# An attention loop run by twos of steps, with scores from one fp32 matmul per 64-row tile

## The chip, the cores and the metric

One core of a Trainium2 chip (trn2) runs the whole program. The metric is the device time of one execution in microseconds (us). The engines are TensorE (PE, with its weight loads shown as PEld), VectorE (DVE), ScalarE (ACT), GpSimd (POOL) and SyncE (SP), which issues the DMAs. Each engine runs its own list of instructions in order, and semaphores make one engine wait for another.

## What is computed

The reference is one transformer block on x (16 batches of 64 rows, width 512) with a context of 16 x 256 rows. Three parts follow each other, each added to x: a cross attention with 16 heads of 32, a gated cumulative mixing with a swiglu feed forward, and a routed spline layer. The change is in the first part, and in the last instructions of the third:

```python
q = _qdq(x) @ _qdq(wq).T + bq            # x: layer-normed
kv = cond @ wkv.T + bkv                  # keys and values of the context
attn = softmax(einsum('bnhd,bmhd->bhnm', q, k) / sqrt(32), axis=-1)
o = einsum('bhnm,bmhd->bnhd', attn, v)
out = _qdq(o) @ _qdq(wp).T + bp
...
out = zeros_like(xf).at[arange(N)[:, None], tok_dims].set(delta)   # spline rows
return x + out
```

## The kernel before, in words

**Steps.** The attention runs over 64 steps u: batch b = u // 4 and group g = u % 4 of four heads (128 of the 512 columns of q and k). Eight steps make one tile t of 128 rows of x (two batches). A step computes the scores of its four heads (64 rows of two heads at a time on the 128 partitions, `scores`, L575), their maxima (`maximum`, L989), the exponentials with their sums (`exponentials`, L791), the transposed weights (L632) and their copy to SBUF (`turned_weights`, L800), and the product with the values (L647). The same step projects one group of keys of the next batch (`project_k`, L550) and a half of a row tile of its values (`project_v`, L563).

**Parts of numbers.** Most matmuls take fp32r operands, split in a high and a low part, and multiply three of the four products (`split3`, L147). The scores do so too: each 64-row tile is three matmuls of 256 columns, low queries by high keys, high by low, high by high, and the two tiles lie in the two halves of the PE's rows. So ACT writes `k_h` (`key_hi`, L702) and `qd_h` (`queries_high`, L719), and the low parts come from DVE (`key_lo`, L867) and from POOL or, for the first two batches, from DVE (`queries_low`, L468 and L937). `qd` is the query spread so that two heads lie on separate row quarters.

**Who waits for whom.** PE's order in a step is: scores of u, transposes of u - 1, values of u - 2, keys and values of the next batch, and then whatever belongs to this step of the tile (L653 to L690: `spread`, `turn_x` at step 2, `project_q` at step 3, `turn_outputs` at step 7, `project_outputs` at step 0). Scores of u wait for the exponentials of u - 1, since they write the same two banks `ps_s`. A projected group of keys has one bank, `ps_k`, and the next group waits for `key_lo` of the one before. ACT's order in a step is: copy of the turned weights, exponentials, key, value, and then `query`, `split_ctx`, `queries_high` and other work that belongs to some steps. DVE's order is: maximum, `query`, `key_lo`, and then a share of other work: codes of the output weight (`WP_STEPS`, steps 4 to 13), the normalisation of x, quantising of outputs.

**Start and end.** `spread(0)` at u = 0 (L529) needs `diag`, which DVE writes after its `queries_low(1)` (L1049). The last batch has no projections beside it, and takes its scores alternately from `ps_s` and `ps_kv`. At the end of the program DVE writes the spline rows and sums of tiles 0 to 3 (L1827), ACT the rows of 4 and 5 (L1699, eight instructions a tile), POOL the rows and sums of 6 and 7 (L1632), and SP stores each tile.

Of the kernel before, what the change touches and what calls it, by code (L numbers as in the profile page):

```python
# [20 lines left out]
P = 128  # L21
# [20 lines left out]
def block_program(nc, a, out):  # L42
# [182 lines left out]
    diag = sb(pa, "diag", [P, KC, P])  # L225
# [30 lines left out]
    k_h = sb(pa, "k_h", [P, 2, G, M], F32R)  # L256
    k_l = sb(pa, "k_l", [P, 2, G, M], F32R)
# [3 lines left out]
    qd_h = sb(pa, "qd_h", [P, 2, G, 2, P], F32R)  # L261
    qd_l = sb(pa, "qd_l", [P, 2, G, 2, P], F32R)
    nmax = sb(pa, "nmax", [P, 2, 2])
# [3 lines left out]
    pT = sb(pa, "pT", [P, 2, 2, 2 * P])  # L267
# [39 lines left out]
    s_khi = sem("s_khi")  # L307
    s_klo = sem("s_klo")
# [6 lines left out]
    s_qh = sem("s_qh")  # L315
# [32 lines left out]
    def key_bank(b, g):  # L348
        return ps_pt[:].rearrange("p c i n -> p (c i n)")[:, 0:M] if b == 0 and g % 2 else ps_k[:, 0:M]

    def score_banks(u):
        return (ps_kv if u > LAST and (u - LAST) % 2 else ps_s)[:, :, 0:M]
# [73 lines left out]
    def attention_gpsimd(pool):  # L426
# [41 lines left out]
        def queries_low(b):  # L468
            pool.wait_ge(s_qh, 4 * (b + 1))
            for j in range(4):  # L470
                r = slice(32 * j, 32 * j + 32)
                c = slice(N * (j % 2), N * (j % 2) + N)
                pool.tensor_tensor(qd_l[r, b % 2, :, j // 2, c], q_f[r, :, b % 2 * N:(b % 2 + 1) * N],  # L473
                                   f32(qd_h[r, b % 2, :, j // 2, c]), ALU.subtract).then_inc(s_qd, 1)
            pool.wait_ge(s_qd, 4 * (b + 1))

# [5 lines left out]
        pool.memset(f32(qd_h[:]), 0.0).then_inc(s_qz, 1)  # L482
        pool.memset(f32(qd_l[:]), 0.0).then_inc(s_qz, 1)
        pool.wait_ge(s_qz, 2)
# [12 lines left out]
        for b in range(B):  # L497
# [3 lines left out]
            if 1 <= b < B - 1:  # L501
                queries_low(b + 1)
# [13 lines left out]
    def attention_tensor(pe):  # L516
# [33 lines left out]
        def project_k(b, g):  # L550

            pe.wait_ge(s_csplit, b + 1)
            if b == 0 and g >= 2:
                pe.wait_ge(s_klo, g - 1)
            elif b >= 1:
                pe.wait_ge(s_klo, G * b + g)
# [18 lines left out]
        def scores(u):  # L575
            b, g = u // G, u % G
            pe.wait_ge(s_klo, u + 1)
            pe.wait_ge(s_qd, 4 * (b + 1))
            if u == LAST + 1:
                pe.wait_ge(s_klo, U)  # L580
                pe.wait_ge(s_vsb, 2 * B)
            elif u > LAST + 1:
                pe.wait_ge(s_exp, 2 * u - 2)
            elif u >= 1:
# [32 lines left out]
        for u in range(U + 2):  # L617
            b, g, t, step = u // G, u % G, u // 8, u % 8
            if u <= LAST:
                scores(u)  # L620
            if LAST <= u < U - 1:
                scores(u + 1)
            if 1 <= u <= U:

                pe.wait_ge(s_exp, 2 * u)
                if u >= 2:
                    pe.wait_ge(s_ptc, u - 1)
                else:
                    pe.wait_ge(s_klo, G)
                for c in range(2):  # L630
                    for i in range(2):
                        ins = pe.transpose(ps_pt[:, c, i], probs[:, (u - 1) % 3, i, c * P:(c + 1) * P], ident[:])  # L632
                ins.then_inc(s_pt, 1)
            if u >= 2:

                b1, g1 = (u - 2) // G, (u - 2) % G
                pe.wait_ge(s_ptc, u - 1)
                pe.wait_ge(s_vsb, 2 * b1 + 2)
                if g1 == 0 and b1 >= 2:
                    pe.wait_ge(s_on, b1 - 1)  # L640
                for i in range(2):
                    for c in range(2):
                        for j in range(2):
                            r = slice(j * N, (j + 1) * N)
                            q = slice(i * P + j * N, i * P + (j + 1) * N)
                            w = slice(g1 * P + (2 * i + j) * DH, g1 * P + (2 * i + j + 1) * DH)
                            ins = pe.matmul(ps_o[b1 % 2][r, w], pT[:, u % 2, c, q], v_sb[:, b1 % 2, c, w],  # L647
                                            start=(c == 0), stop=(c == 1))
                ins.then_inc(s_pv, 1)
            if u < U and b + 1 < B:  # L650
                project_k(b + 1, g)
                project_v(b + 1, g // 2, g % 2)
# [39 lines left out]
    def attention_scalar(act):  # L692
# [26 lines left out]
        def queries_high(b):  # L719
# [3 lines left out]
            for j in range(4):  # L723
                r = slice(32 * j, 32 * j + 32)
                c = slice(N * (j % 2), N * (j % 2) + N)
                nc.scalar.activation(qd_h[r, b % 2, :, j // 2, c], q_f[r, :, b % 2 * N:(b % 2 + 1) * N],  # L726
                                     ACT.Copy).then_inc(s_qh, 1)
# [45 lines left out]
        key_hi(0, 0)  # L773
        copy_x(0)
        key_hi(0, 1)
# [3 lines left out]
        key_hi(0, 2)  # L779
# [4 lines left out]
        key_hi(0, 3)  # L784
        value(0, 1)
        copy_q(3)
        act.wait_ge(s_qz, 2)
        query(0)
        queries_high(0)
        queries_high(1)  # L790
        def exponentials(v):  # L791
            act.wait_ge(s_max, v + 1)
            if v >= 3:
                act.wait_ge(s_pt, v - 2)
            for i in range(2):
                at = 2 * (v % G) + i
                nc.scalar.activation(probs[:, v % 3, i], score_banks(v)[:, i], ACT.Exp, bias=nmax[:, v % 2, i:i + 1],  # L797
                                     accum_out=sums[:, v // 8 % 2, v // G % 2, at:at + 1]).then_inc(s_exp, 1)

        def turned_weights(u):  # L800
            act.wait_ge(s_pt, u)
            if u >= 3:
                act.wait_ge(s_pv, u - 2)
            nc.scalar.activation(pT[:, (u - 1) % 2].rearrange("p c n -> p (c n)"),  # L804
                                 ps_pt[:].rearrange("p c i n -> p (c i n)"), ACT.Copy).then_inc(s_ptc, 1)
# [12 lines left out]
        for u in range(U):  # L818
            b, g, t, step = u // G, u % G, u // 8, u % 8
            if u >= 1:  # L820
                turned_weights(u)
            if step == 3 and t + 1 < T:
                copy_x(t + 1)
# [7 lines left out]
            if u <= LAST:  # L831
                exponentials(u)
            if u == 1:
                act.wait_ge(s_bc, 1)
                nc.scalar.activation(sign_bc[:], ps_m[:], ACT.Copy).then_inc(s_bcc, 1)
            if LAST <= u < U - 1:
                exponentials(u + 1)
            if b + 1 < B:
                key_hi(b + 1, g)
                if g % 2:  # L840
                    value(b + 1, g // 2)
# [4 lines left out]
            if g == 1 and 1 <= b < B - 1:  # L846
                queries_high(b + 1)
# [6 lines left out]
            if u == U - 1:  # L854
# [5 lines left out]
                norm(0)  # L860
        turned_weights(U)
# [4 lines left out]
    def attention_vector(v):  # L866
        def key_lo(b, g):  # L867
            v.wait_ge(s_khi, G * b + g + 1)
# [1174 lines left out]
```

## Time and profile before

| | |
|---|---|
| median of 3 runs | 822.33 us (821.64 to 822.33) |
| profiled execution, its own time | 822.77 us |
| its span, first to last instruction | 821.0 us |
| PE busy | 716.3 us (87%) |
| DVE, ACT, POOL busy | 528.2, 370.0, 364.2 us |
| mean granted clock of the PE | 0.942 of 2.4 GHz |
| attention, first scores to last product with values | 53.9 to 406.9 us of the span |
| cumulative mixing and feed forward | to about 775 us |
| spline layer | to 821.0 us |

A busy PE is not PE at its peak, since matmuls are pipelined and a recorded duration holds the way through the array; what the PE needs for a matmul is read from the distance between the starts of two that follow each other. Idle time of an engine is listed with the instruction that ended it.

### The profile page before, as it was taken

How to read it: one execution, taken by the hardware profiler on the slowest of the kernel's cores; microseconds unless marked ns; L12 is line 12 of the kernel's file. 1: busy time of each engine (PE TensorE's matmuls, PEld its weight loads, DVE VectorE, ACT ScalarE, POOL GpSimd, SP SyncE). 2: the span in 40 equal slices, each digit the busy share in tenths (PEclk: the TensorE clock that was granted, in tenths of full speed). 3: DMA queues.
4: the chain of work that ended last, by engine and by line, in shares of the span. 5: the costliest groups of instructions: out<-in, count | busy, mean ns of one | idle time of the engine just before them, and what ended most of it. 6: DMA issues, size and time to landing. Idle time of an engine off the chain costs nothing.

```text
span 821.0 us, 12635 instructions
## 1 busy us (share of the span) xinstructions
PE 716.3 (87%) x4746; PEld 574.0 (70%) x4746; DVE 528.2 (64%) x975; ACT 370.0 (45%) x812; POOL 364.2 (44%) x285
## 2 busy tenths in 40 slices
PE   0558887999999999999789998999999999999860
PEld 0447676787878777787577776788888788888630
DVE  6966677656565555545858777354434589666687
ACT  3543755656565656564635656312122233212231
POOL 6442478776767676422100004543534335355003
PEclk9978999999999999999579999999999999999955
DMA  9020000040000000000030002423232222310002
GB/s 346 7 103 26 1 28 27 26 181 27 27 26 28 26 27 28 1 2 1 28 128 0 1 1 74 146 81 115 78 115 77 92 79 99 116 39 1 1 1 103
DMA packets 11230, 47.49 MB, mean 58 GB/s; under 512 B 1889, under 2 KB 2209, under 8 KB 10657
## 3 DMA queue, kind: packets, MB, share of 16 engines
q1 hardware_dynamic: 11168, 46.68, 16.2%
q8 instruction: 38, 0.62, 0.3%
q14 instruction: 24, 0.19, 0.1%
HBM read 44.58 MB, written 2.10 MB: 57 GB/s over the span
## 4 chain that ended last, share of the span: by engine, by line
PE 63%; DVE 25%; ACT 7%; issue 4%; POOL 1%; DMA 1%; DVEq 0%; ACTq 0%
PE ps_qkv L149 9%; PE ps_qkv L150 9%; PE ps_qkv L151 9%; PE ps_kv L149 5%; PE ps_kv L150 4%; PE ps_kv L151 4%; PE ps_pt L632 3%; PE ps_s L590 3%; PE ps_o L647 3%; ACT probs L797 3%; DVE nmax L994 2%; ACT k_h L704 1%; DVE k_l L869 1%; DVE stat L176 1%; DVE o_n L1085 1%
## 5 line engine op out<-in xcount | busy, mean ns | idle before, releaser
L1204 POOL TENSOR_TENSOR parts<-raw,parts 128x1536 fp32r<-128x1536 f32 (+1 forms) x38 | 116.7, 3077 | 164.8 <-ACT parts L1198 164.8
L149 PE MATMUL ps_kv<-parts 128*128 128x256 f32 (+1 forms) x376 | 130.8, 348 | 0.0
L150 PE MATMUL ps_kv<-parts 128*128 128x256 f32 (+1 forms) x376 | 123.7, 329 | 0.0
L151 PE MATMUL ps_kv<-parts 128*128 128x256 f32 (+1 forms) x376 | 122.5, 326 | 0.0
L149 PE MATMUL ps_qkv<-yT_h,parts 128*128 128x512 f32 x256 | 101.7, 397 | 3.7 <-POOL parts L1204 3.4
L151 PE MATMUL ps_qkv<-yT_h,parts 128*128 128x512 f32 x256 | 101.3, 396 | 0.0
L150 PE MATMUL ps_qkv<-yT_l,parts 128*128 128x512 f32 x256 | 101.3, 396 | 0.0
L869 DVE SCALAR_TENSOR_TENSOR k_l<-ps_kv,bk,k_h 128x256 fp32r<-128x256 f32 x62 | 30.0, 484 | 107.5 <-ACT k_h L704 107.3
L1671 ACT ACTIVATE xf<-ps_qkv 128x512 f32<-128x512 f32 x32 | 19.0, 595 | 148.8 <-PE ps_qkv L151 148.8
L1725 DVE TENSOR_TENSOR z<-ps_qkv,xf 128x512 f32<-128x512 f32 x32 | 22.1, 691 | 97.8 <-PE ps_qkv L151 95.6
L797 ACT ACTIVATE probs<-ps_s,nmax 128x256 f32<-128x256 f32 x124 | 57.5, 470 | 46.5 <-DVE nmax L994 45.8
L149 PEld LDWEIGHTS ps_kv<-parts 128*128 128x128 f32 x376 | 74.4, 198 | 5.7 <-issue 0.2
L151 PEld LDWEIGHTS ps_kv<-parts 128*128 128x128 f32 x376 | 74.3, 198 | 5.7
L150 PEld LDWEIGHTS ps_kv<-parts 128*128 128x128 f32 x376 | 74.8, 199 | 2.7
L473 POOL TENSOR_TENSOR qd_l<-q_f,qd_h 32x256 fp32r<-32x256 f32 x56 | 42.1, 751 | 61.4 <-ACT qd_h L726 58.1
L804 ACT ACTIVATE pT<-ps_pt 128x512 f32<-128x512 f32 x64 | 38.0, 594 | 66.0 <-PE ps_pt L632 65.7
L149 PEld LDWEIGHTS ps_qkv<-yT_h,parts 128*128 128x128 f32 x256 | 48.1, 188 | 16.0 <-POOL parts L1204 4.6
L151 PEld LDWEIGHTS ps_qkv<-yT_h,parts 128*128 128x128 f32 x256 | 48.1, 188 | 11.6
L150 PEld LDWEIGHTS ps_qkv<-yT_l,parts 128*128 128x128 f32 x256 | 48.1, 188 | 11.5
L1729 DVE CAST hid_h<-z 128x512 fp32r<-128x512 f32 x32 | 52.7, 1647 | 3.2 <-PE ps_y L151 2.1
L479 POOL TENSOR_TENSOR parts<-c_raw,parts 128x1024 fp32r<-128x1024 f32 x16 | 38.4, 2398 | 33.5 <-ACT parts L700 32.9
L994 DVE TENSOR_REDUCE nmax<-ps_s 128x2 f32<-128x512 f32 x62 | 42.8, 691 | 15.9 <-PE ps_s L590 13.8
(392 smaller groups left out, 1651.5 us busy)
## 6 DMA issues: line engine op xcount, KB each, us to landing
raw<-in_wffn SPq DMA_DIRECT2D x32, 768.0 KB, 4.2
c_raw<-in_ctxT SPq DMA_DIRECT2D x16, 512.0 KB, 3.4
raw<-in_wqkvT SPq DMA_DIRECT2D x1, 3072.0 KB, 12.0
raw<-in_wkvT SPq DMA_DIRECT2D x4, 512.0 KB, 8.4
out<-raw SPq DMA_DIRECT2D x8, 256.0 KB, 2.2
x_sb<-in_x SPq DMA_DIRECT2D x1, 1536.0 KB, 12.5
raw<-in_wq SPq DMA_DIRECT2D x1, 1024.0 KB, 6.5
raw<-in_wp SPq DMA_DIRECT2D x1, 1024.0 KB, 4.6
```

What stands on the lines that cost most here:

```text
L149: nc.tensor.matmul(out_ap, ll, rh, start=start, stop=False)
L150: nc.tensor.matmul(out_ap, lh, rl, start=False, stop=False)
L151: return nc.tensor.matmul(out_ap, lh, rh, start=False, stop=stop)
L473: pool.tensor_tensor(qd_l[r, b % 2, :, j // 2, c], q_f[r, :, b % 2 * N:(b % 2 + 1) * N], f32(qd_h[r, b % 2, :, j // 2, c]), ALU.subtract). ...
L479: pool.tensor_tensor(c_l[:, b % 2], c_raw[:, b % 2], f32(c_h[:, b % 2]), ALU.subtract).then_inc(s_csplit, 1)
L590: ins = pe.matmul(banks[:, i], q[r, b % 2, g, i], k[r, b % 2, g], start=(n == 0), stop=(n == 2))
L797: nc.scalar.activation(probs[:, v % 3, i], score_banks(v)[:, i], ACT.Exp, bias=nmax[:, v % 2, i:i + 1], accum_out=sums[:, v // 8 % 2, v // ...
L804: nc.scalar.activation(pT[:, (u - 1) % 2].rearrange("p c n -> p (c n)"), ps_pt[:].rearrange("p c i n -> p (c i n)"), ACT.Copy).then_inc(s_ ...
L869: v.scalar_tensor_tensor(k_l[:, b % 2, g], key_bank(b, g), bk[:, g:g + 1], f32(k_h[:, b % 2, g]), ALU.add, ALU.subtract).then_inc(s_klo, 1)
L994: v.tensor_reduce(nmax[:, u % 2], score_banks(u), X, ALU.max, negate=True).then_inc(s_max, 1)
L1204: ins = nc.gpsimd.tensor_tensor(f_l[:, n % NR, w], f_raw[:, n % NR, w], f32(f_h[:, n % NR, w]), ALU.subtract)
L1729: v.tensor_copy(hid_high(n), hid).then_inc(s_hidh, 1)
```

## The change

The loop takes two steps at a time: PE does the scores of u and u + 1, the transposes of u - 2 and u - 1, the values of u - 3 and u - 2, then two groups of keys. One `tensor_reduce` takes the maxima of two steps. The two turned tiles have two banks (`ps_pt` and `ps_k`), which they share with the projected keys, and `pT` has three buffers. The keys and queries are kept in fp32, without parts, and one fp32 matmul per 64-row tile makes the scores; `key_lo` on DVE and `queries_low` on POOL and DVE are gone. `value` moves ahead of the exponentials on ACT. `diag` lies in the buffer `near`. At the end of the program ACT writes the spline rows of tiles 4 to 7, and DVE adds all eight.

```diff
-    k_h = sb(pa, "k_h", [P, 2, G, M], F32R)
-    k_l = sb(pa, "k_l", [P, 2, G, M], F32R)
+    k_sb = sb(pa, "k_sb", [P, 2, G, M])
-    qd_h = sb(pa, "qd_h", [P, 2, G, 2, P], F32R)
-    qd_l = sb(pa, "qd_l", [P, 2, G, 2, P], F32R)
+    qd = sb(pa, "qd", [P, 2, G, 2, P])
...
+    def pair_banks(p):
+        return (ps_kv if p == U // 2 - 1 else ps_s)[:].rearrange("q i (u m) -> q u i m", u=2)
     def score_banks(u):
-        return (ps_kv if u > LAST and (u - LAST) % 2 else ps_s)[:, :, 0:M]
+        return pair_banks(u // 2)[:, u % 2]
+    def turned_bank(v):
+        if v % 2 == 0:
+            return ps_pt[:].rearrange("p c i n -> p (c i n)")
+        return ps_k if v < LAST else ps_s[:, 1]
...
         def scores(u):
-            pe.wait_ge(s_klo, u + 1)
+            pe.wait_ge(s_k, u + 1)
             pe.wait_ge(s_qd, 4 * (b + 1))
...
+            elif u >= 2 and u % 2 == 0:
                 pe.wait_ge(s_exp, 2 * u)
             banks = score_banks(u)
-            for n, (q, k) in enumerate(((qd_l, k_h), (qd_h, k_l), (qd_h, k_h))):
-                for i in range(2):
-                    r = slice(64 * i, 64 * i + 64)
-                    ins = pe.matmul(banks[:, i], q[r, b % 2, g, i], k[r, b % 2, g], start=(n == 0), stop=(n == 2))
+            for i in range(2):
+                r = slice(64 * i, 64 * i + 64)
+                ins = pe.matmul(banks[:, i], qd[r, b % 2, g, i], k_sb[r, b % 2, g], start=True, stop=True)
...
+        def turn_weights(v):
+            pe.wait_ge(s_exp, 2 * v + 2)
+            if v < LAST:
+                pe.wait_ge(s_k, min(U, v // 2 * 2 + 5 + v % 2))
...
+        for u in range(U + 4):
+            if u % 2 == 0:
+                if u < U - 2:
+                    scores(u)
+                    scores(u + 1)
+                if 2 <= u <= U:
+                    turn_weights(u - 2)
+                    turn_weights(u - 1)
+                if u >= 4:
+                    weigh_values(u - 3)
+                if 2 <= u <= U:
+                    weigh_values(u - 2)
+                if u == LAST:
+                    scores(U - 2)
+                    scores(U - 1)
+            if u % 2 == 0 and b + 1 < B:
                 project_k(b + 1, g)
+                project_k(b + 1, g + 1)
+            if b + 1 < B:
                 project_v(b + 1, g // 2, g % 2)
...
         for u in range(U):
-            if u >= 1:
+            if u % 2 == 0 and u >= 2:
+                turned_weights(u - 1)
                 turned_weights(u)
+            if u % 2 == 0 and 2 <= u <= LAST:
+                value((u - 1) // G + 1, (u - 1) % G // 2)
...
+            if b + 1 < B and u % 2 == 0:
+                key(b + 1, g)
             if step == 4 and t + 1 < T:
                 query(t + 1)
             if g == 0 and b + 2 < B:
                 split_ctx(b + 2)
             if g == 1 and 1 <= b < B - 1:
-                queries_high(b + 1)
+                spread_queries(b + 1)
+            if b + 1 < B and u % 2:
+                key(b + 1, g)
...
-            v.tensor_reduce(nmax[:, u % 2], score_banks(u), X, ALU.max, negate=True).then_inc(s_max, 1)
+            v.tensor_reduce(nmax[:, p % 2], pair_banks(p), X, ALU.max, negate=True).then_inc(s_max, 1)
...
-    ON_V, ON_A, ON_P = [0, 1, 2, 3], [4, 5], [6, 7]
+    ON_V, ON_A = [0, 1, 2, 3], [4, 5, 6, 7]
+    ORDER = [0, 1, 4, 2, 5, 3, 6, 7]
```

In ACT's loop the exponentials of u stand between `value` and the first `key`, those of u + 1 after `split_ctx` and ahead of `spread_queries` (`queries_high` under a new name) and of the second `key`. DVE writes the maxima of a pair at the head of its even step.

## Rows read from the trace of the kernel before

**Rows 1.** Waits from 60 to 160 us: total, times, longest.

```profile
DVE k_l L869 <- ACT k_h L704: 23.3, 15, 3.1
PE ps_s L590 <- ACT probs L797: 11.4, 8, 3.1
```

**Rows 2.** Timeline, PE, first scores of steps 20 and 28: start, duration.

```profile
180.48 0.39 PE L590 MATMUL ps_s<-k_h,qd_l 64*128 64x256 f32 x2
...
221.86 0.39 PE L590 MATMUL ps_s<-k_h,qd_l 64*128 64x256 f32 x2
```

**Rows 3.** Timeline, PE, one step without other work: the head of each part.

```profile
206.22 0.38 PE L590 MATMUL ps_s<-k_h,qd_l 64*128 64x256 f32 x2
206.44 0.28 PE L590 MATMUL ps_s<-k_l,qd_h 64*128 64x256 f32 x2
206.56 0.28 PE L590 MATMUL ps_s<-k_h,qd_h 64*128 64x256 f32 x2
206.77 0.66 PE L632 MATMUL ps_pt<-ident,probs 128*128 128x128 f32 x4
207.35 0.66 PE L647 MATMUL ps_o<-v_sb,pT 128*64 128x32 f32 x16
207.94 0.39 PE L149 MATMUL ps_kv<-parts 128*128 128x256 f32 x1
...
209.47 0.40 PE L149 MATMUL ps_kv<-parts 128*128 128x512 f32 x1
...
210.95 0.39 PE L590 MATMUL ps_s<-k_h,qd_l 64*128 64x256 f32 x2
```

**Rows 4.** Windows, L529 (fp32, full height): length, PE busy, instructions met, clock.

```profile
93.60:93.62 0.02, 0.01 (x1) 1.00 0.00 0
93.60:94.40 0.80, 0.79 (x8) 1.00 0.00 0
```

**Rows 5.** Windows, L647 (fp32, two column tiles), same columns.

```profile
207.35:207.40 0.05, 0.05 (x2) 1.00 0.00 0
207.35:207.46 0.11, 0.11 (x4) 1.00 0.00 0
```

**Rows 6.** Groups by line, ACT and DVE: busy us, mean ns, idle before.

```profile
L797 ACT ACTIVATE probs<-ps_s,nmax 128x256 f32<-128x256 f32 x124 | 57.5, 470 | 46.5 <-DVE nmax L994 45.8
L804 ACT ACTIVATE pT<-ps_pt 128x512 f32<-128x512 f32 x64 | 38.0, 594 | 66.0 <-PE ps_pt L632 65.7
L726 ACT ACTIVATE qd_h<-q_f 32x256 fp32r<-32x256 f32 x64 | 26.3, 411 | 1.2
L700 ACT ACTIVATE parts<-c_raw 128x1024 fp32r<-128x1024 f32 x16 | 16.8, 1050 | 0.0
L716 ACT ACTIVATE q_f<-q_t,bqs,sws 128x128 f32<-128x128 f32 x32 | 13.1, 485 | 1.4 <-DVE q_t L877 1.4
...
L994 DVE TENSOR_REDUCE nmax<-ps_s 128x2 f32<-128x512 f32 x62 | 42.8, 691 | 15.9 <-PE ps_s L590 13.8
```

**Rows 7.** Timeline, start of the loop (steps 0, 1 and 2).

```profile
50.20 3.48 ACT L726 ACTIVATE qd_h<-q_f 32x256 fp32r<-32x256 f32 x8
...
53.94 0.58 PE L590 MATMUL ps_s<-k_h,qd_l 64*128 64x256 f32 x2 [6.24 <-DVE qd_l L942]
...
64.80 0.55 PE L529 MATMUL ps_m<-diag,ones 128*128 128x128 f32 x1 [4.43 <-DVE diag L987]
...
72.45 0.39 PE L590 MATMUL ps_s<-k_h,qd_l 64*128 64x256 f32 x2
```

**Rows 8.** Timeline, last batch: scores of step 60, and ACT's first weight split.

```profile
386.48 0.39 PE L590 MATMUL ps_s<-k_h,qd_l 64*128 64x256 f32 x2 [1.04 <-ACT probs L797]
...
398.56 2.85 ACT L808 ACTIVATE parts<-raw 128x1536 fp32r<-128x1536 f32 x2
```

**Rows 9.** Timeline, end of the program: spline rows and sums.

```profile
806.86 3.50 ACT L1699 ACTIVATE xf<-hot,delta 128x64 f32<-128x64 bf16 x14 [14.52 <-DVE delta L1822]
...
815.79 1.28 DVE L1832 TENSOR_TENSOR raw<-xf,x_sb 128x512 f32<-128x512 f32 x2
```

More of the change, by code:

```diff
@@ L224, in block_program @@
     dsgn = sb(pa, "dsgn", [P, KC])
-    diag = sb(pa, "diag", [P, KC, P])
+    diag = near.rearrange("p (c q) -> p c q", c=KC)
     w_max = sb(pa, "w_max", [P, 2, KC])
@@ L466, in quantise @@
             pool.wait_ge(s_xcode, 2 * t + 2)
[L468 to L475, printed above, removed]
         def split_ctx(b):
@@ L616, in attention_tensor @@
         project_q(0, range(3, 4))
-        for u in range(U + 2):
-            b, g, t, step = u // G, u % G, u // 8, u % 8
[L619 to L650, printed above, removed]
@@ new lines, in weigh_values @@
+        def weigh_values(v):
+            b, g = v // G, v % G
+            pe.wait_ge(s_ptc, v + 1)
+            pe.wait_ge(s_vsb, 2 * b + 2)
+            if g == 0 and b >= 2:
+                pe.wait_ge(s_on, b - 1)
+            for i in range(2):
+                for c in range(2):
+                    for j in range(2):
+                        r = slice(j * N, (j + 1) * N)
+                        q = slice(i * P + j * N, i * P + (j + 1) * N)
+                        w = slice(g * P + (2 * i + j) * DH, g * P + (2 * i + j + 1) * DH)
+                        ins = pe.matmul(ps_o[b % 2][r, w], pT[:, v % 3, c, q], v_sb[:, b % 2, c, w],
+                                        start=(c == 0), stop=(c == 1))
+            ins.then_inc(s_pv, 1)
@@ L772, in attention_scalar @@
         copy_q(0)
-        key_hi(0, 0)
+        key(0, 0)
         copy_x(0)
-        key_hi(0, 1)
+        key(0, 1)
         value(0, 0)
@@ L778, in attention_scalar @@
         copy_q(1)
-        key_hi(0, 2)
+        key(0, 2)
         act.wait_ge(s_dsum, 1)
@@ L835, in attention_scalar @@
                 nc.scalar.activation(sign_bc[:], ps_m[:], ACT.Copy).then_inc(s_bcc, 1)
[L836 to L841, printed above, removed]
+            if step == 3 and t + 1 < T:
+                copy_x(t + 1)
+            if b + 1 < B and u % 2 == 0:
+                key(b + 1, g)
             if step == 4 and t + 1 < T:
@@ L866, in attention_vector @@
     def attention_vector(v):
-        def key_lo(b, g):
-            v.wait_ge(s_khi, G * b + g + 1)
-            v.scalar_tensor_tensor(k_l[:, b % 2, g], key_bank(b, g), bk[:, g:g + 1], f32(k_h[:, b % 2, g]),
-                                   ALU.add, ALU.subtract).then_inc(s_klo, 1)
         def query(t):
@@ L935, in x_scale @@
             v.engine_nop().then_inc(s_xs, 1)
-        def queries_low(b):
-            v.wait_ge(s_qh, 4 * (b + 1))
-            for j in range(4):
-                r = slice(32 * j, 32 * j + 32)
-                c = slice(N * (j % 2), N * (j % 2) + N)
-                v.tensor_tensor(qd_l[r, b, :, j // 2, c], q_f[r, :, b * N:(b + 1) * N],
-                                f32(qd_h[r, b, :, j // 2, c]), ALU.subtract).then_inc(s_qd, 1)
         def x_means(w):
@@ L1024, in attention_vector @@
         row_stats(2)
-        queries_low(0)
         for u in range(END):
             b, g, t, step = u // G, u % G, u // 8, u % 8
-            if u <= LAST:
-                maximum(u)
-            if LAST <= u < U - 1:
-                maximum(u + 1)
+            if u % 2 == 0 and u < U - 2:
+                maxima(u // 2)
+            if u == LAST + 1:
+                maxima(U // 2 - 1)
             p = t - 1
@@ L1826, in feed_forward_vector @@
         v.wait_ge(s_xza, HT)
-        for t in ON_V:
-            dve.link(spline_rows(v, t))
-            v.tensor_tensor(res[:, t], y_o[:, t], x_sb[:, t], ALU.add).then_inc(s_res[t], 1)
-        for i, t in enumerate(ON_A):
-            v.wait_ge(s_rows, SLICE * (i + 1))
+        for t in ORDER:
+            if t in ON_V:
+                dve.link(spline_rows(v, t))
+            else:
+                v.wait_ge(s_rows, SLICE * (ON_A.index(t) + 1))
             v.tensor_tensor(res[:, t], y_o[:, t], x_sb[:, t], ALU.add).then_inc(s_res[t], 1)
```

106 lines of the change are left out of this document (50 added, 56 removed).

## The prediction

> **What bounds the kernel now.** I read the page's busy shares first, then the waits by stretch, then PE's timeline step by step, and last the other engines beside it. PE is the bound from step 20 on: eight steps, one tile, take 221.86 - 180.48 = 41.38 us [rows 2], and in a step without other work one part follows the other without a gap, 210.95 - 206.22 = 4.73 us [rows 3]. Eight such steps are 37.84, so 3.54 us of a tile are its other work (x turned, queries, outputs) and the waits around it.
>
> Before that PE is not the bound. Steps 2 to 19 run from 72.45 [rows 7] to 180.48: 108.0 us, where the later rate would give 18/8 x 41.38 = 93.1. The 14.9 us of excess have their main cause in two waits: PE waits 11.4 us for exponentials, and DVE, which has the codes of the output weight to make in these steps, spends 23.3 us in `key_lo` waiting for ACT's `k_h` [rows 1]. That instruction stands in DVE's queue ahead of the codes and behind nothing but the maximum; so DVE idles first, makes the codes late, and the next maximum comes after them.
>
> At the start, PE's first scores wait for DVE's low queries (6.24 us idle), and `spread(0)` waits 4.43 us for `diag`, which stands behind DVE's next low queries [rows 7]. At the end of the program DVE is the bound, with POOL beside it [rows 9].
>
> **The parts of a pair on PE.** Costs are distances between starts.
> - Scores. Today 0.55 a step: three pairs of fp32r matmuls, the two tiles side by side, 0.12 from pair to pair; entry (0.22) and exit (0.21) cost 0.10 and 0.09 above that [rows 3]. An fp32 matmul is two records: eight for the four of L529, the eighth starting 0.78 after the first, so 0.111 a half of 128 columns [rows 4], by columns 0.22 for 256. Whether the halves of two row tiles run side by side, the score rows [rows 3] cannot say, as their matmuls have one record each. Nearest is L647, fp32 on two column tiles: its halves start two by two, two by 207.40 and four by 207.46 [rows 5], sixteen in the 0.59 to the next part [rows 3]. I read a pair as one half of either tile. Then a pair of steps has four slots: 4 x 0.22 + 0.19 = 1.07, against 1.10 today. Bounds: 1.95 if all eight halves follow each other, and 4 x 0.12 + 0.19 = 0.67 if a half costs what an fp32r matmul of 256 columns does. I take 1.07, by the row nearest to it in kind.
> - Transposes: 0.58 for four, a second four in the same run 4 x 0.11 more: 1.02 against 1.16.
> - Values: 0.59, of which a tenth is the change of shape; the second step adds 8 x 0.06: 1.07 against 1.18.
> - Keys: 1.53 and 12 x 0.12: 2.97 against 3.06. Projected values: 1.48 twice without one exit: 2.87 against 2.96.
>
> Sum 9.00 against 9.46. So the matmuls themselves gain next to nothing, and 0.46 us a pair comes from half as many changes between kinds of matmul.
>
> **What the other engines then do.** Counted from a pair's first score, ACT copies the turned weights from about 1.8, 2 x 0.59, then `value` (taken as long as such a copy) to 3.6, two exponentials of 0.47 to 4.5 [rows 6]. The maximum of two steps is at most 2 x 0.69 behind the scores, so done by 2.6: it is hidden behind the copies. The key waits for PE until 4.9, ends 5.4, the second exponentials at 6.3. PE wants them at 9.0; the cover is 2.7 us. In the pair of steps 4 and 5 `query` (4 x 0.485) and `split_ctx` (1.05) stand ahead of them: 9.3, so PE waits 0.3; then `spread_queries` (4 x 0.41) delays the second key to 11.5, and the transposes that need its bank wait another 0.5. Today's 3.54 holds a wait of this kind too; I add 0.3 a tile (0 to 0.9). What is late next is thus ACT, once a tile. Copies of keys, shared banks and three `pT` buffers cost nothing as long as ACT keeps that cover; DVE without `key_lo` and POOL without `queries_low` have only slack to gain.
>
> **The sum by stages.**
> - Start: the first four of eight `qd_h` instructions (3.48 us) end at 51.9, so scores at about 52.1 instead of 53.94. From there to step 2 PE has scores, 24 + 12 matmuls of keys and values and `spread(0)`: 1.07 + 2.88 + 2.78 + 0.9 = 7.6 at the full clock, with no wait, as `diag` is now made right behind the first maximum. At the lower of the clock's two levels (1.2 of 2.4 GHz), which the durations of L529 and the scores show (0.55 to 0.58 against 0.39) [rows 7], it is twice as much, 15.3. Step 2 starts between 59.8 and 67.4, I take 64.5: **-8** (-5 to -12.6).
> - Steps 2 to 19: a tile becomes 4 x 9.00 + 3.54 + 0.3 = 39.84, so 18 steps 89.6; I add 2 for the single jobs here (`spread(1)`, four turned weights, 0.9 and at most 4 x 0.44) and 2 for the pair of steps 4 and 5, where ACT also has the output weight's first rounding. 93.6 against 108.0: **-14.4** (-4 to -18). The gain over the steady rate rests on DVE no longer idling in `key_lo`.
> - Steps 20 to 59, five tiles: 5 x (41.38 - 39.84) = **-7.7**.
> - Last batch: ACT's weight split now starts 398.56 - 386.48 = 12.1 after the first scores [rows 8]. With the last pair's scores right behind (at 3.2 to 4.3), its maximum 5.7, and five more exponentials and copies in ACT's order, it starts near 9: **-3** (0 to -4).
> - Spline rows: DVE's two last sums take 0.64 each without POOL working beside. Twelve operations of 0.64 to 0.69 end about 8.2 after 806.86; ACT's 32 at 0.25 (14 in 3.50) end at 814.9, and one sum follows: 815.5 against 817.07 [rows 9]: **-1.5** (0 to -2).
>
> Sum -34.6. The profiled execution took 822.77 us (span 821.0, 1.8 around it), the median 822.33, so 0.44 lower. 822.77 - 34.6 = 788.2; I say 788.
>
> **Rivals.**
> 1. *The halves of a tile hold back the other tile.* If matmuls start strictly in order, the second tile's first half starts only beside the first tile's second: five slots a pair instead of four, 0.22 x 31 pairs = +7: 795. Against it: the first two halves start together, where it would have one alone [rows 5]. The Trainium skill has such a rule (TensorE: Matmul & The Clock Gate, Part 3, what overlaps and what doesn't): matmuls start and end in program order, and only weight loads are pulled ahead. By that rule the sum would be 795, and no row here shows an fp32 matmul on row tiles.
> 2. *No overlap of row tiles in fp32.* If such a pair [rows 5] is the two halves of one tile, eight slots: 1.95, +0.88 x 31 = 27, less some 5 of ACT's waits, which the longer pair covers: 810. For it: sixteen halves in 0.59 would also fit one after the other.
> 3. *The early stall stays*, because DVE's shares of two steps now stand between two maxima, or ACT's rounding of the output weight comes late: of the 14.4 only 3.4 remain: 799. Against it: DVE's 23.3 us of waiting are more than PE's 11.4.
> 4. *Slower: weight loads come into the open.* If each fp32 half must load its weights after the half before has ended, a half costs 0.22 + 0.10 (the entry): 8 x 0.32 + 0.09 = 2.65 a pair, +1.58 x 31 = 49, less 5 of waits: 832. It turns the sign from 2.19 us a pair, 0.25 a half. Against it: L529 runs at 0.111 a half with the loads hidden [rows 4].
>
> That the change adds rather than saves matmul time can be; that it doesn't remove `key_lo` and the low queries cannot.
>
> **How the numbers follow.** Four slots and freed DVE, 788: 0.56, with a range of its own of 779 to 797 from the stages' bounds. Rival 1: 0.13; rival 2: 0.15; rival 3: 0.08; rival 4: 0.06; something else that ends within 0.2% of before (about 1.6 us, what a measurement of this kernel can tell from no change): 0.02. All but the last two are faster: 0.92. The range is 777 to 812: it takes in the first four cases, at its lower end a little of the case in which a half costs less than 0.22, and leaves rival 4 and the tails out.
>
> **What would show it.** The profile after should have scores as four records of about 0.22 a step, starting two by two, and a pair of steps in 9.0 on PE; step 2 near 64.5, step 20 near 158, step 60 near 356; no wait of DVE for keys, hardly one of PE for exponentials but once a tile; no POOL at the end, and the last sum 8.6 us behind `delta`. A pair of 9.9 means rival 2, of 10.6 or more rival 4; pairs of 9.0 late and above 11 before step 16 mean rival 3. I am wrong if PE waits in every pair for ACT: for turned weights, or for a bank still holding keys.

## The result, and the profile after

The changed kernel takes 777.43 us (median of 4 runs, 775.86 to 778.61) against 822.33 (821.64 to 826.39), a ratio of 0.9443 with a 95% interval of 0.9408 to 0.9478: 45.8 us less by the ratio. The forecast was 788 in a range of 777 to 812; by the ratio the time is 776.5, half a microsecond under the range, so the direction was right and the gain too small by 11 us.

The profiled execution has a span of 776.1 us; PE is busy for 692.0 us of it (716.3 before), DVE 502.0 (528.2), POOL 316.8 (364.2), ACT 370.1 (370.0), and the mean granted clock is 0.958 (0.942). To see where the time went, each profile is cut at six starts: the first scores, the scores of steps 2, 20 and 60, the first `ps_qkv` projection behind the attention, and ACT's first spline row. The end is what is left of the span, which is given to a tenth.

| profile, us | to first scores | steps 0, 1 | steps 2 to 19 | steps 20 to 59 | last batch | mixing to spline | end | span |
|---|---|---|---|---|---|---|---|---|
| before | 53.94 | 18.51 | 108.03 | 206.00 | 26.24 | 394.14 | 14.14 | 821.0 |
| after | 50.80 | 9.62 | 94.57 | 193.44 | 23.54 | 393.00 | 11.13 | 776.1 |
| after less before | -3.14 | -8.89 | -13.46 | -12.56 | -2.70 | -1.14 | -3.01 | -44.9 |
| forecast | -1.8 | -6.1 | -14.4 | -7.7 | -3 | 0 | -1.5 | -34.6 |

The 393 of the mixing and feed forward lies between 392.7 and 394.2 in every profile of this study, so its -1.14 is scatter. So are up to 2.3 us ahead of the first scores: four of the kernels below begin the loop at 48.5 to 48.7 although nothing before that point differs from the changed kernel, and the changed kernel itself, profiled again, begins it at 49.0.

A plain pair of steps on PE in the timeline after (start, duration), the answer to [rows 3]:

```profile
154.99 1.13 PE L585 MATMUL ps_s<-k_sb,qd 64*128 64x256 f32 x8
156.06 0.66 PE L622 MATMUL ps_pt<-ident,probs 128*128 128x128 f32 x4
156.55 0.60 PE L622 MATMUL ps_kv<-ident,probs 128*128 128x128 f32 x4
157.08 1.13 PE L637 MATMUL ps_o<-v_sb,pT 128*64 128x32 f32 x32
158.13 0.38 PE L149 MATMUL ps_pt<-parts 128*128 128x256 f32 x1
...
163.94 0.49 PE L585 MATMUL ps_s<-k_sb,qd 64*128 64x256 f32 x2
```

Scores 1.07, transposes 1.02, values 1.05, and 8.95 from pair to pair, where the forecast has 1.07, 1.02, 1.07 and 9.00. This is a pair of steps 4 and 5, for which the forecast had PE wait 0.3 for ACT: there is no gap. The next pair has the 0.32 at its transposes that was put at 0.5. The trace's windows over that pair's scores (length, PE busy with the instructions met, PEld, clock, DMA) show how the halves start:

```profile
154.97:155.00 0.03, 0.01 (x2) 0.01 (x2) 1.00 0.00 0
154.97:155.34 0.37, 0.35 (x4) 0.33 (x6) 1.00 0.00 0
154.97:155.56 0.59, 0.57 (x6) 0.53 (x8) 1.00 0.00 0
154.97:155.78 0.81, 0.79 (x8) 0.69 (x8) 1.00 0.00 0
```

Two by two, four slots about 0.22 apart. The waits after, from 60 to 160 us, beside [rows 1]:

```profile
DVE nmax L994 <- PE ps_s L585: 10.8, 5, 3.3
PE ps_s L585 <- ACT probs L807: 2.3, 2, 1.8
PE ps_kv L622 <- ACT k_sb L713: 0.8, 2, 0.4
```

DVE's 23.3 us of waiting for keys are gone, and PE's 11.4 for exponentials have become 2.3. DVE now waits mostly for PE (10.8 us for scores, 5.8 for the output weight), and twice for ACT's share of the output weight (3.3 and 2.7). The start in the timeline after, beside [rows 7]:

```profile
50.80 2.08 PE L585 MATMUL ps_s<-k_sb,qd 64*128 64x256 f32 x8 [4.38 <-ACT qd L736]
...
54.12 1.43 DVE L988 TENSOR_SCALAR work<-ident,dsgn 128x128 f32<-128x128 f32 x4
...
54.67 0.35 PE L151 MATMUL ps_pt<-parts 128*128 128x256 f32 x1
54.86 0.28 PE L149 MATMUL ps_pt<-parts 128*128 128x256 f32 x1
...
58.04 1.05 PE L523 MATMUL ps_m<-work,ones 128*128 128x128 f32 x8
```

`diag` (in `near`, here `work`) is written right behind the first maximum, and `spread(0)` no longer waits. PE's durations fall from 0.41 to 0.28 at about 54.8, some 4 us behind the first scores: the granted clock goes from 0.50 to 1.00 there, the upper of its two levels (1.2 and 2.4 GHz). Before, PE stood still from 60.4 to 64.8 and was at the lower level again until 70.6. The last batch and the end, beside [rows 8, 9]:

```profile
348.43 1.13 PE L585 MATMUL ps_s<-k_sb,qd 64*128 64x256 f32 x8
...
357.27 1.51 ACT L818 ACTIVATE parts<-raw 128x1536 fp32r<-128x1536 f32 x1
...
764.97 7.79 ACT L1686 ACTIVATE xf<-hot,delta 128x64 f32<-128x64 bf16 x32 [14.53 <-DVE delta L1809]
...
772.80 0.69 DVE L1819 TENSOR_TENSOR raw<-xf,x_sb 128x512 f32<-128x512 f32 x1 [0.62 <-ACT xf L1686]
```

ACT's weight split starts 8.8 behind the last batch's first scores (forecast 9, before 12.1), and the last sum ends 8.52 behind `delta` (forecast 8.6, before 10.21).

### The profile page after: what moved, and what is told of

Its sections match the earlier page's. It is cut to its first block, busy times and chain, and to the rows that moved or that the text cites. A ratio compares the mean times of both kernels' runs of the same rounds, so it can differ in the third digit from the quotient of the medians.

```text
span 776.1 us, 12198 instructions
## 1 busy us (share of the span) xinstructions
PE 692.0 (89%) x4618; PEld 561.9 (72%) x4618; DVE 502.0 (65%) x873; ACT 370.1 (48%) x828; POOL 316.8 (41%) x224
## 4 chain that ended last, share of the span: by engine, by line
PE 73%; DVE 14%; ACT 9%; issue 3%; POOL 1%; DMA 0%; ACTq 0%; DVEq 0%
PE ps_qkv L149 10%; PE ps_qkv L150 10%; PE ps_qkv L151 10%; PE ps_kv L149 4%; PE ps_kv L150 4%; PE ps_kv L151 4%; PE ps_o L637 4%; PE ps_s L585 3%; PE ps_pt L149 3%; PE ps_pt L150 2%; PE ps_pt L151 2%; PE ps_kv L622 2%; PE ps_pt L622 2%; ACT q_f L726 2%; ACT qd L736 1%
## 5 line engine op out<-in xcount | busy, mean ns | idle before, releaser
L149 PE MATMUL ps_kv<-parts 128*128 128x256 f32 (+1 forms) x256 | 89.8, 351 | 0.0
L150 PE MATMUL ps_kv<-parts 128*128 128x256 f32 (+1 forms) x256 | 87.4, 341 | 0.0
L151 PE MATMUL ps_kv<-parts 128*128 128x256 f32 (+1 forms) x256 | 87.0, 340 | 0.0
L994 DVE TENSOR_REDUCE nmax<-ps_s 128x4 f32<-128x1024 f32 x31 | 38.0, 1224 | 62.1 <-PE ps_s L585 61.6
L151 PEld LDWEIGHTS ps_kv<-parts 128*128 128x128 f32 x256 | 49.4, 193 | 5.5
L149 PEld LDWEIGHTS ps_kv<-parts 128*128 128x128 f32 x256 | 49.8, 194 | 4.3
L150 PEld LDWEIGHTS ps_kv<-parts 128*128 128x128 f32 x256 | 49.7, 194 | 3.5
L1190 ACT ACTIVATE parts<-raw 128x1536 fp32r<-128x1536 f32 x32 | 47.3, 1479 | 5.1 <-PE ps_y L151 5.1
L814 ACT ACTIVATE pT<-ps_pt 128x512 f32<-128x512 f32 x32 | 19.1, 596 | 60.7 <-PE ps_pt L622 60.7
L149 PE MATMUL ps_qkv<-parts,hT_l 128*128 128x512 f32 x96 | 39.5, 411 | 6.1 <-DVE hT_l L1301 6.1
```

The costliest lines, as they stand in the source:

```text
L149: nc.tensor.matmul(out_ap, ll, rh, start=start, stop=False)
L150: nc.tensor.matmul(out_ap, lh, rl, start=False, stop=False)
L151: return nc.tensor.matmul(out_ap, lh, rh, start=False, stop=stop)
L994: v.tensor_reduce(nmax[:, p % 2], pair_banks(p), X, ALU.max, negate=True).then_inc(s_max, 1)
L1190: nc.scalar.activation(f_h[:, n % NR], f_raw[:, n % NR], ACT.Copy).then_inc(s_fh, 1)
```

## Experiments

The stages of the kernels that answer for one part each, cut as above:

| profile, us | to first scores | steps 0, 1 | 2 to 19 | 20 to 59 | last batch | end |
|---|---|---|---|---|---|---|
| scores alone | 50.94 | 10.27 | 98.51 | 204.09 | 23.02 | 14.13 |
| the same with `key_lo` kept | 49.77 | 12.20 | 112.56 | 211.40 | 25.20 | 14.08 |
| before, `key_lo` late | 51.58 | 16.34 | 104.68 | 202.82 | 22.78 | 14.31 |
| before, `diag` early | 53.97 | 13.23 | 109.68 | 206.02 | 26.23 | 14.05 |
| by twos, split scores | 53.95 | 14.90 | 113.60 | 218.86 | 23.85 | 11.06 |
| the same, `key_lo` late | 53.67 | 11.82 | 102.07 | 197.23 | 23.22 | 11.07 |
| changed, old end | 48.70 | 9.57 | 92.96 | 193.42 | 23.52 | 14.08 |
| changed, codes earlier | 48.48 | 10.43 | 89.77 | 193.42 | 23.54 | 10.95 |

### The scores alone

```diff
-            for n, (q, k) in enumerate(((qd_l, k_h), (qd_h, k_l), (qd_h, k_h))):
-                for i in range(2):
+            for i in range(2):
...
-                    ins = pe.matmul(banks[:, i], q[r, b % 2, g, i], k[r, b % 2, g], start=(n == 0), stop=(n == 2))
+                ins = pe.matmul(banks[:, i], qd[r, b % 2, g, i], k_sb[r, b % 2, g], start=True, stop=True)
...
-                key_lo(b + 1, g)
...
-                queries_low(1)
```

> The kernel before with the second half of the change alone: keys and queries in fp32 without parts, one fp32 matmul per 64-row tile for the scores, `key_lo` and both `queries_low` gone; the loop still goes step by step, and the end of the program is as before. The scores are then computed as one fp32 product instead of three products of parts. Theory (two sources of gain that add up): a step's scores cost two slots, 0.33 + 0.30 = 0.63 by the starts in the changed kernel, against 0.55, so +0.08 x 64 = +5; the start gains 8 to 12 as in the changed kernel, steps 2 to 19 gain 5 to 10 because DVE no longer waits for keys; steps 20 to 59 gain nothing or lose 3. Together about -14, near 808 (802 to 814), and DVE has no wait for keys. Rival (going by twos makes nearly all of the gain of steps 2 to 19): only the start gains, less 5 for the scores: 815 to 820.

Measured: 797.3 us, ratio 0.9677 (0.9647 to 0.9706), less than either expected. Step 2 starts 11.2 earlier and steps 2 to 19 gain 9.5, as in the theory; but steps 20 to 59 gain 1.9 where it had a loss at most, and the last batch 3.2, which it left out. PE in one plain step:

```profile
205.64 0.70 PE L573 MATMUL ps_s<-k_sb,qd 64*128 64x256 f32 x4
206.27 0.66 PE L615 MATMUL ps_pt<-ident,probs 128*128 128x128 f32 x4
...
210.47 0.49 PE L573 MATMUL ps_s<-k_sb,qd 64*128 64x256 f32 x2
```

0.63 for the scores and 4.83 for the step, 0.1 more than before [rows 3]. So on PE the fp32 matmul is the dearer form, and what gains is what it takes away elsewhere.

### The same, with `key_lo` kept

```diff
+            if b + 1 < B:
+                key_lo(b + 1, g)
```

> The kernel with the scores alone changed (fp32 scores, step by step) with `key_lo` put back on DVE at its old place, still waiting for the key and releasing its bank as before; what it writes is used by nothing. Theory (a DVE that waits in order for keys is what cost steps 2 to 19, and part of each later tile): all that the scores alone gained after step 2 goes back, 9.5 in steps 2 to 19 and 1.9 plus the 0.09 x 40 that the scores now cost in steps 20 to 59, while the 11 of the start stay but for 1 or so: 812 to 818. Rival (the low queries, or the shorter list of DVE, made it): 797 to 802.

Measured: 820.68, ratio 0.9971 (0.9948 to 0.9994): nearly all of the gain is gone, so the rival falls: the low queries, which are still left out, and DVE's other work didn't make it. The cause is as in the theory, the size above its range of 812 to 818: steps 2 to 19 are 4.5 longer than before and steps 20 to 59 5.4. At 0.1 a step the dearer scores are 1.8 and 4.0 of these; the rest was not followed further. Its waits from 60 to 160 us:

```profile
DVE k_l L854 <- ACT k_sb L689: 26.3, 16, 2.8
PE ps_s L575 <- ACT probs L782: 14.8, 8, 4.7
```

### Before, with `key_lo` behind the step's other work

```diff
-            if b + 1 < B:
-                key_lo(b + 1, g)
             if t >= 2 and step == 0:
...
                 outputs_codes(p)
+            if b + 1 < B:
+                key_lo(b + 1, g)
```

> The kernel before with one edit: `key_lo` moved on DVE from ahead of a step's other work to behind it. Theory (the wait for keys at the head of DVE's list is the cost, not the 0.48 us that `key_lo` takes): steps 2 to 19 shrink from 108.0 to 99 to 103, and steps 20 to 59 lose the 0.63 us that the scores wait once a tile for a late maximum, 3 in all: 808 to 815. Rival (`key_lo` costs by its work, or the key's bank is now freed later and PE waits for that): 820 or more.

Measured: 810.08, ratio 0.9836 (0.9806 to 0.9866), as the theory has it. Nothing is computed differently; only DVE's order changed. Steps 20 to 59 gain 3.2 as expected. Steps 2 to 19 gain 3.4, less than the 5 to 9 expected; PE waits once for 5.5 us for a key's bank. Steps 0 and 1 gain 2.2 and the last batch 3.5, which the theory had left out; the 2.4 ahead of the first scores are scatter.

### Before, with `diag` ahead of the low queries

```diff
-                queries_low(1)
                 v.wait_ge(s_dsgn, 1)
                 for n in range(KC):
                     diagonal(n, dsgn[:, n:n + 1])
+                queries_low(1)
```

> The kernel before with one edit: DVE writes `diag` ahead of its `queries_low(1)` in step 0, so that `spread(0)` need not wait for them. Theory (the start's stall is this order, 4.4 us of waiting and a clock that falls in it): step 2 starts 4 to 7 us earlier and the whole gains 3 to 7: 816 to 820. Rival (the next stall, in steps 2 to 19, takes it back because DVE is the bound there): within 2 us of before, 821 to 824.

Measured: 818.14, ratio 0.9954 (0.9926 to 0.9982). Steps 0 and 1 gain 5.3, and steps 2 to 19 give 1.7 back. The theory holds.

### By twos alone, with split scores

```diff
-            for i in range(2):
+            for n, (q, k) in enumerate(((qd_l, k_h), (qd_h, k_l), (qd_h, k_h))):
+                for i in range(2):
...
             if step == 4 and t + 1 < T:
                 query(t + 1)
+            if b + 1 < B:
+                key_lo(b + 1, g)
...
+                queries_low(b + 1)
```

> The changed kernel with the split scores put back: the loop by twos, the shared banks and the new end of the program stay, but keys and queries have their high and low parts again, `key_lo` on DVE and `queries_low` on POOL and DVE are back, and a tile's scores are three fp32r matmuls. Theory: a pair of scores costs 0.22 + 5 x 0.12 + 0.21 = 1.03 against 1.07, so a plain pair stays near 8.9 to 9.0; steps 20 to 59 keep nearly all of their 12.6 us, the last batch and the end their 3 + 3; the start gains nothing, and steps 2 to 19 gain 4 to 10 as DVE again waits for keys: 796 to 804. Rival 1 (by twos makes nearly all the gain of steps 2 to 19): 790 to 794. Rival 2 (`key_lo` now holds the banks that the turned weights need, and PE waits for DVE in every pair): 810 or slower.

Measured: 826.59, ratio 1.0048 (1.0019 to 1.0076): slower than before, and my theory fell. A plain pair is 8.79, a little less than expected; but a tile of 38.9 in the changed kernel is here 44.4 to 47.3 in the first four of the five. (The profiled execution took 831.57, one of the longer ones.) Rival 2 has the time, not the reason: PE waits for `k_l` 6.7 us in all. Lines of DVE and PE from steps 22 to 25:

```profile
199.44 0.48 DVE L900 SCALAR_TENSOR_TENSOR k_l<-ps_pt,bk,k_h 128x256 fp32r<-128x256 f32 x1 [1.46 <-ACT k_h L730]
...
203.71 1.36 DVE L379 TENSOR_SCALAR o_code<-work 128x512 bf16<-128x512 f32 x1
...
205.22 0.58 PE L385 MATMUL ps_m<-identb,o_code 128*128 128x128 bf16 x4 [3.87 <-DVE o_code L379]
...
214.54 0.48 DVE L900 SCALAR_TENSOR_TENSOR k_l<-ps_pt,bk,k_h 128x256 fp32r<-128x256 f32 x1 [5.89 <-ACT k_h L730]
```

DVE stands in `key_lo` for 1.46 and 5.89 us here (122.4 us in 51 waits in all), the outputs' codes behind it come late, PE waits 3.87 for them (18.4 in six waits), and its next matmuls (0.58 instead of 0.40) run at the lower level, a granted clock of 0.50 from 205 to 214 us. Whether it is this order that costs, the next run tells.

### The same, with `key_lo` behind the step's other work

The edit is that of `key_lo` late, above.

> The kernel by twos with split scores (826.6), with `key_lo` moved on DVE from ahead of a step's other work to behind it; nothing else differs. Theory (in a loop by twos ACT writes the odd key only behind the second exponentials, so `key_lo` at the head of DVE's step holds up the quantising of outputs and the output weight's codes, PE then waits for these once a tile, 18 us in all, and its clock falls): the waits for codes go, 796 to 808. Rival (`key_lo` costs by the banks that it holds, or by DVE's total of work): above 815.

Measured: 794.26, ratio 0.9662 (0.9629 to 0.9696), 32 us less for one instruction's place in DVE's order. The waits for codes go (18.4 us to 1.5), and a tile takes 39.66. The wait of rival 2 is there as well, and has grown: PE now waits 15.9 us for `k_l`, which holds a bank longer when it comes late. So what by twos (with the new end) is worth depends on DVE's wait: with `key_lo` ahead it loses 3 to 4 us (823.3 to 826.6), with `key_lo` late it gains 16 (810.1 to 794.3), with `key_lo` gone 20 (797.3 to 777.4).

### The order of the score matmuls

```diff
+            pe.wait_ge(s_k, u + 2)
             for i in range(2):
-                r = slice(64 * i, 64 * i + 64)
-                ins = pe.matmul(banks[:, i], qd[r, b % 2, g, i], k_sb[r, b % 2, g], start=True, stop=True)
+                for w in range(u, u + 2):
+                    r = slice(64 * i, 64 * i + 64)
+                    ins = pe.matmul(score_banks(w)[:, i], qd[r, b % 2, w % G, i], k_sb[r, b % 2, w % G],
+                                    start=True, stop=True)
```

> The changed kernel with the four score matmuls of a pair in another order: row tile 0 of both steps first, then row tile 1 of both. Theory (matmuls start nearly in order, and a half of one row tile runs beside the other tile only when its neighbour in the program is of that tile): seven slots of 0.22 instead of four, +0.66 a pair x 31 = +20 at most, less some waits of ACT that this covers: 790 to 797. Rival (each row tile takes its matmuls by itself, however they are ordered): four slots, 776 to 778.

Measured: 776.9, ratio 0.9428 (0.94 to 0.9456): four slots, the rival. But two readings allow this: a half of either tile, or the two halves of one matmul together. All four matmuls on one row tile tell them apart; this kernel leaves out the products of the other row tile, so two of a step's four heads are not its own:

```diff
-                r = slice(64 * i, 64 * i + 64)
+                r = slice(0, 64)
```

> The changed kernel with all four score matmuls of a pair on row tile 0, so that two of the four heads of a step are computed from the keys and queries of the other two. Theory (each row tile runs its matmuls one half after the other, and the two tiles side by side): eight halves of 0.22 follow each other, 1.95 a pair instead of 1.07, +0.88 x 31 = 27, less up to 5 of waits that the longer pair covers: 798 to 804, with eight starts 0.22 apart. Rival (the two halves of one matmul run side by side and the tiles one after the other): four starts of two each, as in the changed kernel, and 775 to 778; the order of the tiles could then not have mattered.

Measured: 803.79, ratio 0.98 (0.9772 to 0.9829). The windows over its scores, and under them those of the other order of tiles:

```profile
163.00:163.02 0.02, 0.02 (x1) 0.02 (x1) 1.00 0.00 0
163.00:163.33 0.33, 0.33 (x2) 0.30 (x3) 1.00 0.00 0
163.00:163.55 0.55, 0.55 (x3) 0.49 (x4) 1.00 0.00 0
163.00:164.92 1.92, 1.92 (x8) 1.41 (x8) 1.00 0.00 0
```

```profile
160.64:160.90 0.26, 0.25 (x2) 0.26 (x4) 1.00 0.00 0
160.64:161.00 0.36, 0.35 (x4) 0.36 (x6) 1.00 0.00 0
160.64:161.42 0.78, 0.77 (x8) 0.75 (x8) 1.00 0.00 0
```

On one row tile the halves start one by one, 0.22 apart, and the scores take 1.92 instead of 1.07. So in the changed kernel it is a half of either tile that starts together, and in the other order the first half of tile 1 starts with the first of tile 0, although four halves of tile 0 stand ahead of it in the program. The trace has a mark for this: the record that raises the scores' semaphore, the second half of tile 1's first matmul, is the fourth of the eight to start, and in the program it is the sixth. Seven slots would be needed if matmuls started strictly in order; the windows show four. The Trainium skill (TensorE: Matmul & The Clock Gate, Part 3, what overlaps and what doesn't) has matmuls start and end in program order; for the starts of fp32 matmuls on two row tiles this trace differs.

### The old end of the program

```diff
-    ON_V, ON_A = [0, 1, 2, 3], [4, 5, 6, 7]
+    ON_V, ON_A, ON_P = [0, 1, 2, 3], [4, 5], [6, 7]
...
+        for t in ON_P:
+            pool_c.link(spline_rows(pool, t))
```

> The changed kernel with the end of the program as before: ACT writes the spline rows of tiles 4 and 5, POOL rows and sums of 6 and 7, DVE the rest. Theory: the last sum 1.7 us later behind `delta` and the stores behind it 1.3 us longer, as the two traces show: +3.0, 780 to 781. Rival (the forecast's term): +1.5, 779; a difference in the stores is then chance.

Measured: 778.29, ratio 0.945 (0.9422 to 0.9479), under both forecasts, and it tells nothing beside 0.9443. The traces do: the end takes 14.08 instead of 11.13, and 14.05 to 14.31 in every kernel with the old one. So the new end is worth 3 us in the traces, which is less than these times can tell.

### What is left in steps 2 to 19

In the changed kernel steps 12 to 15 take 23.8 us, the same steps of a later tile 18.7. DVE waits for ACT's last rounding of the output weight, and the maximum of steps 12 and 13, whose scores start at 110.96, comes only behind it:

```profile
111.46 1.30 DVE L974 SCALAR_TENSOR_TENSOR raw<-wp_t,w_nh,raw 128x512 f32<-128x512 f32 x1 [2.75 <-ACT wp_t L826]
...
115.88 1.22 DVE L994 TENSOR_REDUCE nmax<-ps_s 128x4 f32<-128x1024 f32 x1
```

Two attempts:

```diff
-    NEAR_AT = (3, 4, 8, 11)
+    NEAR_AT = (3, 4, 8, 10)
```

> The changed kernel with ACT's last rounding of the output weight moved from step 11 to step 10. In its trace DVE waits 2.75 us for that rounding at step 11, the maximum of steps 12 and 13 comes late, PE waits 1.83 us for exponentials at step 14 and runs at the lower clock until 129.75. Theory (this one wait is what is left over in steps 2 to 19): 3 to 5 us less, 772 to 774. Rival (the scale of the outputs that stands behind it on DVE makes the maximum late anyway): 776 to 778.

Measured: 775.79, ratio 0.9429 (0.94 to 0.9458): nearly the rival's time, no different from the changed kernel's, but not its reason. PE's wait for exponentials is down to 0.4 us, and another has come, as DVE is late with the outputs' codes; beside POOL its instructions had become longer:

```profile
116.30 1.60 POOL L452 TENSOR_TENSOR x_n<-x_t,x_q 128x512 f32<-128x512 f32 x1
116.79 1.40 DVE L140 TENSOR_SCALAR work<-work,o_inv 128x512 f32<-128x512 f32 x1
...
132.29 0.38 PE L381 MATMUL ps_m<-identb,o_code 128*128 128x128 bf16 x4 [2.08 <-DVE o_code L375]
```

```diff
-    WP_STEPS = {4: (0, 1), 5: (1, 4), 6: (4, 6), 7: (6, 9), 8: (9, 10), 9: (10, 13), 10: (13, 15), 11: (15, 17), 12: (17, 18), 13: (18, 20)}
-    NEAR_AT = (3, 4, 8, 11)
+    WP_STEPS = {4: (0, 2), 5: (2, 5), 6: (5, 8), 7: (8, 10), 8: (10, 13), 9: (13, 15), 10: (15, 18), 11: (18, 20)}
+    NEAR_AT = (3, 4, 6, 8)
```

> The changed kernel with the output weight's roundings on ACT at steps 3, 4, 6, 8 instead of 3, 4, 8, 11 and its codes on DVE done by step 11 instead of 13. In the changed kernel steps 12 to 15 take 23.8 us where the same steps of a later tile take 18.7; moving the last rounding alone moved the wait from the exponentials to the outputs' codes and gained next to nothing. Theory (DVE has too much to do in steps 12 to 15, and slack before): 2 to 5 us less, 772 to 775. Rival (DVE is then late in steps 6 to 9 instead): 776 or more.

Measured: 772.59, ratio 0.9384 (0.9353 to 0.9414); steps 2 to 19 take 89.77 instead of 94.57. Both once more on one chip:

> The changed kernel itself, timed on one chip beside the version with earlier codes of the output weight, as the intervals of the two so far touch. If the earlier codes are worth the 4.8 us that steps 2 to 19 lose in the trace, this is 776 to 778 and the other 4 to 6 us faster; if part of it was the chip or the profile, less than 2 us lie between them.

> The version with earlier codes of the output weight again, beside the changed kernel on one chip. Theory: 771 to 773, and 4 to 6 us faster than the changed kernel. Rival: less than 2 us between them.

Measured: 776.02 (774.75 to 778.54) and 772.38 (771.14 to 773.96), ratios 0.9423 (0.9397 to 0.9449) and 0.9382 (0.9357 to 0.9407). No run of the one lies among the other's, and 3.6 us lie between the medians, a little under the 4 to 6 expected; so this version is faster than the changed kernel too, by about 0.5%, by a list of due steps alone.

## Why the forecast was too small, step by step

**Right.** The parts of a pair on PE: 8.95 against 9.00, with the scores at four slots of 0.22 and the row tiles side by side, which one row tile alone confirms; rivals 1 and 2 fall with it, rival 4 by 0.22 a half. The last sum: 8.52 behind `delta` against 8.6.

**Right in the number, in part by luck.** Steps 2 to 19: -13.5 against -14.4. At the measured rate 18 steps are 87.5 us, 2.1 less than forecast, so 7.0 are left over where the forecast had added 4. Rival 3 came in part: the pairs of steps 12 and 14 take 11.09 and 12.68, above the 11 given as its sign, through ACT's late rounding, and cost some 5 of the 11 that it would have cost. Last batch: -2.7 against -3, which was put down to the order of the last scores. But before, the last `key_lo` held up this batch's first maximum as well:

```profile
386.74 0.48 DVE L869 SCALAR_TENSOR_TENSOR k_l<-ps_kv,bk,k_h 128x256 fp32r<-128x256 f32 x1 [1.45 <-ACT k_h L704]
...
389.06 0.69 DVE L994 TENSOR_REDUCE nmax<-ps_s 128x2 f32<-128x512 f32 x1
```

With `key_lo` late alone, and the scores in their old order, the weight split starts 8.6 behind the first scores: as early as in the changed kernel.

**"Steps 20 to 59, five tiles: -7.7": measured -12.6, the largest miss.** A tile takes 38.91, not 39.84. Four pairs are 0.2 shorter than forecast. The 0.3 added for ACT in steps 4 and 5 didn't come: there is no gap. The rest, 0.43, was in a term that I had taken over whole, the 3.54 of other work and waits, which measured 38.91 - 4 x 8.95 = 3.11. One of its waits stood in the trace before:

```profile
197.69 0.80 DVE L369 TENSOR_SCALAR o_code<-work 128x512 bf16<-128x512 f32 x1
198.52 0.69 DVE L994 TENSOR_REDUCE nmax<-ps_s 128x2 f32<-128x512 f32 x1
...
200.41 0.39 PE L590 MATMUL ps_s<-k_h,qd_l 64*128 64x256 f32 x2 [0.63 <-ACT probs L797]
```

Once a tile the maximum comes behind the outputs' codes, these behind `key_lo`, and PE waits 0.63. The sentence that DVE without `key_lo` and POOL "have only slack to gain" was wrong here for DVE: `key_lo` late alone takes 3.2 us off these steps, 0.64 a tile. Against this 0.63 the changed kernel has the new 0.32 at the transposes; the 0.1 that is still missing was not followed further.

**"Start: -8": measured -12.0.** The work was sized right and the share of the lower clock was not. From the first scores to step 2 are 9.62 us, 4.0 of them at the lower level, worth 2.0 at the upper, and 5.6 behind them: 7.6, the forecast's sum to the tenth. The forecast's 12.4 has 9.6 us of it at the lower level. The first scores came 1.3 before the forecast as well. From DVE's scaled queries (`q_t`) to the first scores are 4.34 us (46.46 to 50.80) instead of 6.20 (47.74 to 53.94): 1.86 less, the forecast's 1.8. The 1.3 lie ahead of `q_t` and are within the scatter of that stretch: in the kernel with `key_lo` late, where nothing ahead of the loop differs from the kernel before, `q_t` starts at 45.38.

**"Spline rows: -1.5": measured -3.0.** The last sum is 1.7 earlier behind `delta`, near the forecast. The other 1.3 lies between the last sum and the span's end, 3.93 before and 2.61 after, a term that the forecast put at nothing. Before, SP issues two stores behind the last sum (at 817.27 and 817.65), as its list ends with tile 7, whose sum POOL had done at 813.27; after the change one is left (at 773.51). That is about 0.6 of it. The other 0.7 lies between the last issue and the end, and why was not tried. The old end alone shows the 3.

**What adding stages couldn't show:** the halves of the change are not independent. The scores alone gain 26 us, by twos alone loses 3 to 4, both together gain 46. By twos has a gain only because `key_lo` is gone or late; at its old place it costs 23 us step by step (797.3 to 820.7), and by twos the gain turns into a loss. So a rival in which the change ends slower would have been better built on this wait than on the weight loads.

## What to carry to other kernels

An instruction that waits for another engine costs what stands behind it in its own queue; before removing it or its inputs, try it at the end of the step, which took 13 us off one kernel and 32 off another here. A block of "other work and waits" that is carried over whole should be opened first, wait by wait, as the change may reach into it. And two halves of a change need not add up: one of them may lose without the other.

## What the runs showed of the hardware that was not expected

In these runs two row tiles take their fp32 matmuls as two separate sequences, 0.22 a half of 256 columns, also where four halves of one tile stand ahead of the other's in the program (above). A score tile's one fp32 matmul costs PE slightly more here than three fp32r matmuls: 4.83 against 4.73 a step, 8.95 against 8.79 a pair.

One wait of PE costs more than its length. In the changed kernel:

```profile
122.05 1.14 PE L585 MATMUL ps_s<-k_sb,qd 64*128 64x256 f32 x8 [1.83 <-ACT probs L807]
...
129.33 0.41 PE L150 MATMUL ps_pt<-parts 128*128 128x256 f32 x1
129.54 0.41 PE L151 MATMUL ps_pt<-parts 128*128 128x256 f32 x1
129.75 0.35 PE L149 MATMUL ps_kv<-parts 128*128 128x256 f32 x1
129.94 0.28 PE L150 MATMUL ps_kv<-parts 128*128 128x256 f32 x1
```

PE stood still for 1.83 us, and from 123.1 to 129.8 the granted clock is 0.50, the lower level: matmuls of 256 fp32r columns last 0.41 and start 0.21 apart until 129.75, and then 0.28 and 0.12 apart. These 6.7 us hold work of about 3.4 at the upper level, so 3.3 more are lost, together the 5.1 by which steps 12 to 15 are longer than later ones. With earlier codes the wait is 0.4 us, and steps 2 to 19 gain 4.8.

DVE's instructions stretch beside POOL's: the same L140 took 1.40 us beside POOL in the kernel with one rounding moved, and in the changed kernel

```profile
119.13 0.49 DVE L140 TENSOR_SCALAR work<-work,o_inv 128x512 f32<-128x512 f32 x1
```

The Trainium skill (GPSIMD Engine Reference, Specifications) says that GpSimd shares its SBUF interfaces with VectorE, with contention for some kinds of DVE instruction; these two rows agree with that. So a list of due steps for DVE has to mind what POOL does at that time.
